# Attention logits formed by a rank-52 product on TensorE, and a new order of the vector work

## The edit

The terms are kept as a high and a low half (low = value less high) and both go to the scratch tensor. `sum_left` (52 x 128) holds, for each token, its own terms' high and low halves and rows of ones; `sum_right` (52 x 24 x 64) holds marks that pick a head and graph, and the neighbour terms' high and low rows. Four products on TensorE of 52 x 128 by 52 x 384 give own plus neighbour terms in PSUM. ScalarE copies them times 0.2 to `a1`, VectorE takes the maximum of both. Broadcast reads, both additions, the transpose and `nbr`, `own_row`, `own` go. On VectorE `mask0`, the scores' maximum, one multiplication by the reciprocal sum and the scores' sum stand earlier, the residual additions and the second layer's statistics later; on GpSimd the first subtraction of the row maximum stands before `x1l`. Heads are held in another order.

```diff
@@ -41,14 +41,16 @@
     EPS = 1e-5
     HEADS_PER_TILE = P // DH1
     LAST = 4
-    CONSTS = 9
+    MEMSETS, FIRST_MARKS, CONSTS = 10, 13, 15
     BIAS_LOADS = 16 * (4 + P // DH1 + 1)
     BIAS0_READY = 7
 
 
 
     ROWS = 2 * HEADS_PER_TILE
-    scratch = nc.dram_tensor("terms_scratch", (2, KT, ROWS, C), F32).ap()
+    OWN = J1 * B
+    RANK = 2 * OWN + 4
+    scratch = nc.dram_tensor("terms_scratch", (2, 2, 2, 2, KT, C), F32).ap()
 
     ctx = ExitStack()
     with ctx:
@@ -107,10 +109,9 @@
         h = [sb(f"h{i}", [P, G, D]) for i in range(2)]
         thT = sb("thT", [P, KT, C])
         gate = [sb(f"gate{i}", [P, KT, C]) for i in range(2)]
-        terms = sb("terms", [P, C])
-        nbr = [sb(f"nbr{i}", [P, J1, C]) for i in range(2)]
-        own_row = [sb(f"own_row{i}", [J1 * B, P]) for i in range(2)]
-        own = sb("own", [P, J1 * B])
+        terms = sb("terms", [P, 2, C], F32R)
+        sum_left = sb("sum_left", [RANK, P], F32R)
+        sum_right = sb("sum_right", [RANK, OWN, N], F32R)
         a1 = sb("a1", [P, J1, C])
         st1 = sb("st1", [P, 3, J1 * B])
...
@@ -159,8 +161,9 @@
 
 
 
-        stage_0, stage_1, wf_full = (t[:, :, :].rearrange("p j t -> p (j t)")[:, 0:KT * D].rearrange("p (k n) -> p k n", n=D)
-                                     for t in (*nbr, a1))
+        wf_full, stage_0 = (t[:, 0:KT * D].rearrange("p (k n) -> p k n", n=D) for t in (
+            a1[:, :, :].rearrange("p j t -> p (j t)"), p1T[:, :, :, :, :].rearrange("p g h j n -> p (g h j n)")))
+        stage_1 = stage[:, :, :]
         stages = {"wq": stage_0, "wk": stage_1, "wv": stage_0, "wf": wf_full, "w1": stage_1, "hw": stage_0}
         ORDER = list(stages)
 
@@ -192,11 +195,11 @@
         def stat1(what, part):
             return stat1_out(what, part).unsqueeze(2).broadcast_to([P, HALF1, N])
 
-        def own_part(part):
-            return own[:, part * HALF1:(part + 1) * HALF1].unsqueeze(2).broadcast_to([P, HALF1, N])
-
-        def nbr_part(i, part):
-            return blocks(nbr[i])[:, part * HALF1:(part + 1) * HALF1, :]
+        def logits(part):
+            return pair[2 + part][:, :, 0:KT * P]
+
+        def a1_half(part):
+            return a1[:, part * KT:(part + 1) * KT, :].rearrange("p j t -> p (j t)").rearrange("p (h n) -> p h n", h=2)
 
         def rows_of(g):
             return pair[3][:, :, g * KT * N:(g + 1) * KT * N].rearrange("p h (f n) -> p h f n", n=N)
@@ -280,7 +283,7 @@
                 for kind, w in enumerate((w_src, w_dst)):
                     wr = w.rearrange("(f a) e -> a e f", a=HEADS_PER_TILE)
                     for q in range(HEADS_PER_TILE):
-                        c = kind * HEADS_PER_TILE + (q % 2) * 2 + q // 2
+                        c = (q % 2) * 4 + kind * 2 + q // 2
                         sp.dma_start(w_terms[q * DH1:(q + 1) * DH1, :, c], wr[q], allow_slow_non_contiguous=True).then_inc(s_terms_load, 16)
 
             def offset(T, k):
@@ -312,22 +315,19 @@
 
             def exchange(T, par, on, k):
 
-                i = (par + k) % 2
-                wait(sp, s_add1, T, on, k + 2, 1, 1)
-                wait(sp, s_add1b, T, on, k + 2, 1, 1)
-                wait(sp, s_own_t, T, on, k + 2, 1, 1)
-                wait(sp, s_terms_sb, T, on, k, 1, 1)
+                wait(sp, s_terms_hi, T, on, k, 1, 1)
+                wait(sp, s_terms_lo, T, on, k, 1, 1)
+                wait(sp, s_logit, T, on, k + 1, 2, 2)
                 for f in range(KT):
-                    sp.dma_start(scratch[i, f], terms[32 * f:32 * f + ROWS, :]).then_inc(s_scratch, 16)
+                    sp.dma_start(scratch[:, :, :, :, f, :].rearrange("l h k u c -> (h k u) l c"),
+                                 terms[32 * f:32 * f + ROWS, :, :].bitcast(F32)).then_inc(s_scratch, 16)
                 wait(sp, s_scratch, T, on, k, 16 * KT, 16 * KT)
-                for half in range(2):
-                    sp.dma_start(own_row[i][:, half * N:(half + 1) * N],
-                                 scratch[i, :, 2 * half:2 * half + 2].rearrange("f u (b n) -> f (u b) n", n=N)).then_inc(s_own_row, 16)
-                for half in range(2):
-                    r = HEADS_PER_TILE + 2 * half
-                    sp.dma_start(nbr[i][half * N:(half + 1) * N, :, :].rearrange("p (f u) t -> p f (u t)", f=KT),
-                                 scratch[i, :, r:r + 2].rearrange("f u t -> f (u t)").unsqueeze(0).broadcast_to([N, KT, 2 * C])
-                                 ).then_inc(s_nbr, 16)
+                sp.dma_start(sum_right[2 * OWN:RANK, :, :].bitcast(F32),
+                             scratch[:, :, 1].rearrange("l h u f c -> (l h) (u f c)")
+                             ).then_inc(s_rows, 16)
+                for low in range(2):
+                    sp.dma_start(sum_left[low * OWN:(low + 1) * OWN, :].bitcast(F32),
+                                 scratch[low, :, 0].rearrange("h u f (b n) -> (u f b) h n", n=N)).then_inc(s_rows, 16)
 
             def step(T, par, on):
                 if not isinstance(T, int):
...
@@ -376,9 +376,23 @@
             pool.memset(eps_first[:, :], EPS).then_inc(s_const, 1)
             pool.memset(eps_last[:, :], 4 * EPS).then_inc(s_const, 1)
             pool.memset(zero[:, :], 0.0).then_inc(s_const, 1)
-            pool.wait_ge(s_const, CONSTS - 1)
+            pool.memset(sum_left[:, :].bitcast(F32), 0.0).then_inc(s_const, 1)
+            pool.memset(sum_right[:, :, :].bitcast(F32), 0.0).then_inc(s_const, 1)
+            pool.wait_ge(s_const, MEMSETS)
             pool.affine_select(out=ident[:, :], in_=ident[:, :], compare_op=ALU.not_equal, fill=1.0, base=0,
                                pattern=[[-1, P]], channel_multiplier=1).then_inc(s_const, 1)
+
+            def mark_rows(low):
+
+                pool.affine_select(out=sum_left[:, :].rearrange("p (h n) -> p h n", n=N),
+                                   in_=sum_left[:, :].bitcast(F32).rearrange("p (h n) -> p h n", n=N), compare_op=ALU.not_equal, fill=1.0,
+                                   base=-2 * OWN - 2 * low, pattern=[[-1, 2], [0, N]], channel_multiplier=1).then_inc(s_const, 1)
+                pool.affine_select(out=sum_right[:, :, :], in_=sum_right[:, :, :].bitcast(F32), compare_op=ALU.not_equal, fill=1.0,
+                                   base=-low * OWN, pattern=[[-1, OWN], [0, N]], channel_multiplier=1).then_inc(s_const, 1)
+
+            mark_rows(0)
+            pool.wait_ge(s_const, FIRST_MARKS)
+            mark_rows(1)
 
             def input_low(T, par, on, k):
                 i = (par + k) % 2
@@ -396,18 +410,15 @@
 
             def step(T, par, on):
                 if on(3):
-                    wait(pool, s_own, T, on, 3, 1, 1)
-                    wait(pool, s_nbr, T, on, 3, 32, 32)
-                    wait(pool, s_t1, T, on, 4, 2, 2)
-                    pool.tensor_tensor(a1_part(1), nbr_part(1 - par, 1), own_part(1), ALU.add).then_inc(s_add1b, 1)
+                    wait(pool, s_max1, T, on, 3, 2, 1)
+                    pool.tensor_tensor(a1_part(0), a1_part(0), stat1(0, 0), ALU.subtract).then_inc(s_sub1, 1)
                 if on(2):
                     wait(pool, s_x1t_sb, T, on, 2, 2, 2)
                     wait(pool, s_gate, T, on, 3, 3, 3)
                     pool.tensor_tensor(x1l[:, :, :], x1T[par][:, :, :], x1h[:, :, :].bitcast(F32), ALU.subtract).then_inc(s_x1l, 1)
                 if on(3):
-                    for part in range(2):
-                        wait(pool, s_max1, T, on, 3, 2, part + 1)
-                        pool.tensor_tensor(a1_part(part), a1_part(part), stat1(0, part), ALU.subtract).then_inc(s_sub1, 1)
+                    wait(pool, s_max1, T, on, 3, 2, 2)
+                    pool.tensor_tensor(a1_part(1), a1_part(1), stat1(0, 1), ALU.subtract).then_inc(s_sub1, 1)
                 if on(-1):
                     input_low(T, par, on, -1)
                 if on(0):
@@ -461,6 +472,14 @@
                 wait(act, s_sub1, T, on, 3, 2, part + 1)
                 act.activation(a1_part(part), a1_part(part), ACT.Exp).then_inc(s_exp1, 1)
 
+            def leaky(T, on):
+
+                if on(3):
+                    for part in range(2):
+                        wait(act, s_logit, T, on, 3, 2, part + 1)
+                        wait(act, s_t1, T, on, 4, 2, 2)
+                        act.activation(a1_half(part), logits(part), ACT.Copy, scale=ALPHA).then_inc(s_slope, 1)
+
             input_high(-1, 1, lambda k: k == -1, -1)
             high_half(2)
             act.wait_ge(s_bias_load, BIAS_LOADS)
@@ -482,9 +501,13 @@
                         b = bank[m % 2]
                         act.activation(qT[:, m, :], b[:, 0:C], ACT.Identity, bias=bq_col[:, m:m + 1]).then_inc(s_qk_sb, 1)
                         act.activation(kT[:, m, :], b[:, C:2 * C], ACT.Identity, bias=bk_col[:, m:m + 1]).then_inc(s_qk_sb, 1)
+                        if m == 1:
+                            leaky(T, on)
                     if not on(1):
```

(92 more changed lines are left out.)

## What the kernel has to compute

```python
h = jnp.einsum('bnd,ade->bane', feat_in, W)
th = jnp.tanh(h)
attn_src = jnp.einsum('bane,aeo->bano', th, w_src)
attn_dst = jnp.einsum('bane,aeo->bano', th, w_dst)
attn = attn_src + jnp.swapaxes(attn_dst, 2, 3)
attn = jnp.where(attn >= 0, attn, LEAKY_ALPHA * attn)
mask = ~adj[:, None, :, :]
attn = jnp.where(mask, jnp.float32(-999.0), attn)
attn = jax.nn.softmax(attn, axis=-1)
feat_out = jnp.einsum('banm,bame->bane', attn, h) + b
...
feat_out = jax.nn.elu(feat_out)
gate = jax.nn.sigmoid(feat_in @ H_w.T + H_b)
return gate * feat_out + (1.0 - gate) * feat_in
```

## The kernel as it stood

| | before |
|---|---|
| median of 3 runs | 1071.56 us (1069.03 to 1079.06) |
| the profiled execution | 1075.96 us, span 1074.2 us, mean granted clock 0.948 |
| TensorE busy | 910.9 us (85%) |
| VectorE busy | 821.2 us (76%) |
| ScalarE busy | 573.9 us (53%) |
| GpSimd busy | 608.4 us (57%) |
| DMA | 70.59 MB, 61789 packets |
| `nbr<-terms_scratch` | 64 DMAs of 384.0 KB, 5.9 us from issue to landing |

### Its profile

One profiled execution on the slowest core, in us unless ns is written; L12 is line 12 of the kernel. 1 busy time (PEld: TensorE's weight loads), 2 busy tenths in 40 slices (PEclk: granted clock), 3 DMA queues, 4 the chain that ended last, 5 costly groups with the idle time before them and its releaser, 6 DMA issues. The chain is left out here.

```text
span 1074.2 us, 33211 instructions
## 1 busy us (share of the span) xinstructions
PE 910.9 (85%) x13030; PEld 825.4 (77%) x13030; DVE 821.2 (76%) x1261; ACT 573.9 (53%) x1192; POOL 608.4 (57%) x493
## 2 busy tenths in 40 slices
PE   5898989999898989989898998889889898996531
PEld 5797888888788878878788888878888888885521
DVE  3437978788788877878887788889887787887663
ACT  4354556556555565656555556555455555554332
POOL 1536756565675655557755565677555557655432
PEclk9999999999899999999999999999999998997775
DMA  7121222323122332211223222112233221111110
GB/s 217 49 55 38 68 64 79 79 78 77 33 60 61 77 77 77 77 50 45 74 61 77 77 77 77 44 50 75 61 77 77 77 51 42 48 48 48 48 46 30
DMA packets 61789, 70.59 MB, mean 66 GB/s; under 512 B 17584, under 2 KB 49456, under 8 KB 61744
## 3 DMA queue, kind: packets, MB, share of 16 engines
q1 hardware_dynamic: 61744, 69.96, 24.5%
HBM read 56.57 MB, written 13.37 MB: 65 GB/s over the span
## 5 line engine op out<-in xcount | busy, mean ns | idle before, releaser
L402 POOL TENSOR_TENSOR a<-nbr,own 128x768 f32<-128x768 f32 x32 | 69.8, 2183 | 295.3 <-DMA nbr<-terms_scratch 286.3
L410 POOL TENSOR_TENSOR a<-a,st 128x768 f32<-128x768 f32 x64 | 115.0, 1796 | 50.7 <-DVE st L618 50.7
L462 ACT ACTIVATE a<-a 128x768 f32<-128x768 f32 x64 | 54.1, 845 | 124.9 <-POOL a L410 123.2
L581 DVE SCALAR_TENSOR_TENSOR u<-el,b_neg,pair 128x384 f32<-128x384 f32 x64 | 36.4, 611 | 92.8 <-ACT el L477 92.8
L483 ACT ACTIVATE qT<-pair,bq_col 128x256 f32<-128x256 f32 x96 | 45.7, 476 | 113.9 <-PE pair L704 113.9
L702 PE MATMUL pair<-xh,wq_hi 128*128 128x256 f32 x288 | 87.5, 304 | 19.0 <-POOL xl L387 13.9
L611 DVE SCALAR_TENSOR_TENSOR a<-a 128x768 f32<-128x768 f32 x64 | 98.0, 1531 | 1.1
L676 DVE TENSOR_SCALAR x<-y,mv,rstd 128x384 f32<-128x384 f32 x64 | 74.3, 1200 | 28.2 <-POOL rstd L395 28.2
L702 PE MATMUL pair<-x1h,hw_hi 128*128 128x256 f32 x288 | 90.0, 313 | 0.0
L718 PE MATMUL pair<-ident,z 64*128 64x64 f32 x384 | 21.1, 247 | 73.6 <-DVE cl L634 63.3
L406 POOL TENSOR_TENSOR x1l<-x1T,x1h 128x768 fp32r<-128x768 f32 x32 | 79.3, 2479 | 4.7 <-ACT x1T L495 4.7
(11 more groups left out here) (125 smaller groups left out, 3167.8 us busy)
## 6 DMA issues: line engine op xcount, KB each, us to landing
nbr<-terms_scratch SPq DMA_DIRECT2D x64, 384.0 KB, 5.9
xt<-x_feat SPq DMA_DIRECT2D x32, 384.0 KB, 6.3
xtok<-x_tok SPq DMA_DIRECT2D x32, 384.0 KB, 6.5
out<-res SPq DMA_DIRECT2D x32, 384.0 KB, 2.5
terms_scratch<-terms SPq DMA_DIRECT2D x96, 8.0 KB
adj<-adj_heads SPq DMA_DIRECT2D x32, 32.0 KB, 6.2
adj<-adj_nodes SPq DMA_DIRECT2D x64, 16.0 KB, 5.3
own_row<-terms_scratch SPq DMA_DIRECT2D x64, 6.0 KB
```

The lines of the kernel that those rows point to most:

```text
L402: pool.tensor_tensor(a1_part(1), nbr_part(1 - par, 1), own_part(1), ALU.add).then_inc(s_add1b, 1)
L410: pool.tensor_tensor(a1_part(part), a1_part(part), stat1(0, part), ALU.subtract).then_inc(s_sub1, 1)
L462: act.activation(a1_part(part), a1_part(part), ACT.Exp).then_inc(s_exp1, 1)
```

## A guess before measuring

Bound: TensorE's idle 2.80 us awaiting VectorE's cl, delayed by the nbr read. 31.05 - 2.8 + 1.1 = 29.35, plus 0.5 gives 29.85 us a step; 37 us saved over 31 steps, less 1 to 2 at start: 1036 us, range 1012 to 1064.

## Measured

Faster: a run takes 5.8% less time than it did.

The changed kernel takes 1011.27 us (median of 4 runs, 1009.82 to 1012.22) against 1073.61 us for the kernel before, measured beside it (median of 4, 1069.03 to 1079.06; the table above has the median of three of these runs). The ratio is 0.9416, with a 95% interval of 0.9367 to 0.9465. The way was forecast rightly, the size was not: 1036 us was predicted, with 1012 to 1064 as the range.

The account below looks back on a forecast made before the run.

Parts of the forecast that it names:

- What was forecast of VectorE: VectorE up to cl: begins on the logits 1.3 us earlier, needs 0.4 us less, so cl comes about 1.7 us earlier.
- The 0.4 us less of vector work: VectorE before cl: some 1.4 us less work, counted as 0.4 because the scores' sum and maximum now stand before cl.
- The idle time before the transposes of `z`: TensorE's wait for VectorE's cl, 2.80 us a step, was claimed to vanish nearly whole.
- first term: TensorE's added products: four of about 0.34 us each, less 0.3 for the dropped transpose, 1.1 us more a step.
- The second term: TensorE's gate product waits for the residual addition, now behind the sum of the scores: 0.5 us a step, an estimate.
- the 1 to 2 us that the start was to cost: Kernel start: more constants to set up were to lose 1 to 2 us once.

## Looking back

### Why the prediction was right in direction and wrong in size

**The main cause of the measured outcome** is that VectorE no longer waits for a broadcast read of 768 KB a step, and so TensorE no longer waits for VectorE. Before, VectorE sat idle 1.2 us a step on average (up to 2.4) for the neighbour terms, then did 11 us of work before it gave `cl`, and TensorE, at the transposes of `z`, was idle for 2.3 us on average (up to 2.9) until `cl` was there. In the traces, 200 to 900 us (us in total, times, longest; first VectorE's wait before, then TensorE's wait before, then TensorE's with the read cut):

```profile
DVE a L607 <- DMA nbr<-terms_scratch: 26.7, 22, 2.4
PE pair L718 <- DVE cl L634: 53.4, 23, 2.9
```

```profile
PE pair L719 <- DVE cl L635: 27.4, 24, 1.2
```

In the kernel before, with the read cut to 4 of its 64 equal copies and all additions and leaky passes kept, the time fell from 1077.4 to 1025.7 us, 51.6 us; the whole change brought 62.3 us. The prediction said this, and it was right.

**The wait is not the whole of it.** The 62.3 us are a gain of about 88 us and a loss of about 22: with the product kept and the old orders of VectorE and GpSimd put back, the kernel took 989.2 us. Of those 88 us the end of the wait is 51.6, and the other 36.5 (1025.7 less 989.2) come from what else the product takes away: both additions, the leaky passes in exchange for shorter maxima, the copy of the own terms, and the meeting of VectorE with GpSimd that makes one vector operation of a step 1.15 us longer. TensorE's added work is already taken off them. How they divide among these was not tried.

**What was forecast of VectorE.** The prediction had it begin 1.3 us earlier and need 0.4 us less up to `cl`, so `cl` 1.7 us earlier. Counted from the start of ScalarE's `el`, it begins 1.95 us earlier (6.37 us behind it, 8.32 before) and needs the same time (11.04 against 11.05). `cl` comes 1.96 us earlier. The prediction took 0.28 us off the earlier start for `no_edge`, which moves behind `z`; but before, `no_edge` stood ahead of `z`, so `z` itself ends that much earlier. It also left out that the copy of the own terms and its wait of 0.32 us for TensorE go. The 0.4 us less of vector work did not come. The idle time before the transposes of `z` was forecast to vanish whole in the sum: it fell from 2.80 to 0.21 us.

**The step that failed, first term: what the four products cost TensorE.** The prediction took 0.34 us for each, the length of a record of a product of 128x384, less 0.3 for the dropped transpose, 1.1 us a step. But such records overlap. The trace of the kernel before already had the price, in its products of 128x384 with `wf`, which start 0.18 us apart:

```profile
468.46 0.34 PE L703 MATMUL pair<-wf_lo,ch 128*128 128x384 f32 x1
468.64 0.34 PE L704 MATMUL pair<-wf_hi,cl 128*128 128x384 f32 x1
```

In the changed kernel it is the same. Four products hold the engine for 0.89 us, from the start of the group to the start of the next product, and with each issued twice, eight hold it for 1.59 us: 0.175 us each behind the first four. The dropped transpose held it for 511.99 - 511.66 = 0.33 us. The net is 0.56 us, not 1.1: half a microsecond in each of 31 steps, 17 us of the miss of 25. The Trainium skill tells the two figures apart (TensorE: Matmul & The Clock Gate, "Single matmul latency" and "Back-to-back issue gap"): for a single bf16 product a latency of (398 + N) / 2.4 ns at the full clock, and for the isolated gap between two starts N / 2.4 + 2.5 ns. Worked out for 384 columns, as an estimate by these sections of the Trainium skill, these are 326 and 162.5 ns. The second section of the Trainium skill adds that in a stream of weight loads and products the spacing is another, longer than the formula at 128 columns and shorter at 512. The trace of the changed kernel, with fp32r operands of 52 rows and a weight load for each product, agrees with the first (records of 327 ns at least, 335 in the median) and lies a little above the second (175 ns); no run here shows a spacing shorter than the formula.

**The second term: the wait for `y`.** The prediction set 0.5 us a step for the residual addition, which now stands behind the sum of the scores while TensorE's gate product waits for it. The wait is there, but it is 0.18 us. With the residual additions alone put back ahead of that sum, the kernel took 1002.9 us, 8.4 us less, so this place of the new order costs 0.3 us a step; 0.2 us too much was set, 6 us. The two terms make 23 of the 25 us. The 0.21 us of idle time that stayed before the transposes of `z` goes the other way, about 6 us in 31 steps. So some 8 us are left that were not taken apart; the 1 to 2 us that the start was to cost, and did not, are among them.

**What the prediction did not see: a lower clock before.** In the profiled run of the kernel before, 9 of 27 full steps show a mean granted clock of 0.90 to 0.95. In one of them TensorE stands idle for 2.60 us before the transposes of `z`, and the clock is at 1.2 GHz in place of 2.4 for about the next 3.4 us. With eight products that compute nothing of use put into that gap the clock stayed at 1.00, a step took 30.77 us in place of 31.06, and the kernel took 1065.7 us against 1076.2. (Ten steps in a row of the kernel before that kept the full clock take 30.73 us each.) So about 10 us of the 62 (7 to 20 by the interval) come back because the change closes this gap; with the read cut, the gap was 1.1 us and the clock 1.00 too, so those 51.6 us include them. The prediction's sum started from a step of 31.05 us at the full clock with a gap of 2.80 us. The mean step is as long (31.06), but made up otherwise: its gap is 2.3 us, and TensorE's work takes about 0.57 us more than at the full clock (28.12 against 27.55 in those ten steps). The two differences cancel nearly, so this left little error in the total, by luck. Gaps of 2.6 to 2.8 us were followed by the lower clock in some steps and not in others: the step with the gap of 2.80 us kept 1.00.

**The new order is not part of the gain.** The change was told as two things, the product and new orders of the vector work. With the product kept and the old orders of VectorE and GpSimd put back, the kernel took 989.2 us: 22 us less than the changed kernel, 8.2% less than before. With the mask and the maximum of the scores ahead of `cl`, and the sum of the scores ahead of `y`, TensorE waits 0.21 and 0.18 us a step; with the old order both waits are gone and TensorE is idle for 0.47 us of a step of 28.49. The prediction did price these places, as 1.0 of 1.4 us given back before `cl` and 0.5 us at `y`, but it never asked what the product would bring without them. Which of the moves makes up the part of the 22 us that the residual additions do not (8.4 us) was not tried one by one.

**What limits the changed kernel** is, as the runs are read here, one loop that runs through TensorE, ScalarE and VectorE: TensorE's first products, ScalarE's copies and exponential, VectorE's `cl` and `y`, TensorE's gate product. With each logit product issued twice, the added work went in nearly whole: the step grew by 0.67 of 0.70 us, and the kernel took 1030.7 us. It did not even use up the waits for `cl` and `y`, since VectorE came later by as much: its wait for ScalarE's exponential grew from 0.63 to 1.32 us in the steps shown. ScalarE's part in the loop was not tested by an edit of its own.

**The read's bytes cost nothing that could be measured.** With the two reads of 384 KB back in the changed kernel, and VectorE made to wait for them, the time was 1013.5 us against 1011.3: issued 0.75 us behind the small rows they had landed in time, and no wait came back in the full steps. So that run shows the cause only from one side: the traffic without the wait costs next to nothing. The wait itself was measured by taking it out of the kernel before (51.6 us), not by putting it back into the changed one. Why a read in runs of 2 KB landed after 6.1 us and one in longer runs after 5.1 was not isolated.

### What to carry to other kernels

Price added products by the distance between starts in a group of them, never by the length of a record. In a software pipeline the value of a change lies in the wait that it ends for the engine that closes the loop: here one read ahead of 11 us of vector work was worth 5%, while 25 MB of traffic that nobody waited for cost at most 2 us of 1011. When a change moves work and also reorders it, take the two apart: the order laid out anew cost a quarter of what the product had brought (22 of 88 us).

### What the runs showed of the hardware that was not expected

- TensorE fell to 1.2 GHz after 2.60 us of idle time, for about 3.4 us, in a kernel that keeps it busy for 90% of a step; eight products in the gap, which left 1.0 us of it on average and 1.5 at most, kept it at 2.4 GHz in all 27 full steps.
- A vector operation with two inputs in SBUF that begins while GpSimd runs one as well can more than double: `z` took 0.96 us alone and 2.11 us beside GpSimd's addition, and the first leaky pass of the kernel before 2.11 us against 0.95 for the second. The maximum that replaced it has one input in PSUM: it takes 0.94 us (489.55), and GpSimd's subtraction, which begins 0.17 us behind it, takes 1.48 us, as elsewhere. Where an operation of VectorE with two inputs in SBUF began first, GpSimd's operation was the longer one: in the kernel after, its multiplication takes 2.12 us (498.76) beside VectorE's (498.60, 0.95 us), and the same shape 1.48 us elsewhere. The Trainium skill (GPSIMD Engine Reference, "1. Specifications") says that GpSimd's SBUF interfaces are shared with VectorE, with contention against vector instructions with two SBUF inputs; the traces agree and give its size.
